# Layer 0 three graphs ahead of the heads instead of two, with the fill written as one list per engine

## The chip, the cores and the metric

One core of one Trainium2 chip runs the whole program. The metric is device time in microseconds (us) of one execution, the median over several runs. TensorE (PE) multiplies and transposes, VectorE (DVE), ScalarE (ACT) and GpSimd (POOL) work elementwise, and the sync engine (SP) issues most of the DMAs. Each engine runs its own instructions in the order written, and they meet only at semaphores.

## The reference, cut to what matters

There are 32 graphs of 256 nodes with 256 features. Each goes through two layers, each followed by a residual and a layer norm:

```python
q, k, v = x @ Wq.T + bq, x @ Wk.T + bk, x @ Wv.T + bv
p = adj * exp(q @ k.T)
x = layernorm(x + (p / p.sum(2)) @ v)            # layer 0
q, k, v = per_head(x @ Wq1.T + bq1), ...          # layer 1, 8 heads of 32
s = (q @ k.T) * 32 ** -0.5 * (adj + adj)
o = softmax(s) @ v
x = layernorm(x + o @ Wo1.T + bo1)
```

All data are float32. The kernel gets float32 quality out of a faster format by splitting an operand into a rounded part (`_hi`) and a remainder (`_lo`) and multiplying three times (hi·hi, hi·lo, lo·hi): one such stage of 256x256 is 12 matmuls.

## The kernel before

The work on a graph is cut into stages, and each engine has a hand-written order of them for one **round** t (`TENSOR_ORDER`, `SCALAR_ORDER`, `VECTOR_ORDER`, `GPSIMD_ORDER`, lines 54 to 94). A round works on four graphs at once. In `step` (L607 on TensorE, L770, L921, L450 and L363 on the others) `front` is t + 2 and does layer 0 (stages `w`, `s0`, `v0`, `a0` on TensorE, each 12 matmuls; `p0` the exponential, `p0m` its product with adj, `p0T` and `p0T_lo` its two parts, `h0` the residual). `mid` is t + 1 and gets its layer norm (`stats0`, `rstd0`, `norm0`, giving `x1`), its transpose `x1T` and the head inputs `q` and `k`. Graph t itself runs its eight heads: `scores:n`, `mask:n` (DVE, L902), `neg:n` (POOL, L448), `exp:n` (ACT, L761), `transpose:n` and the copy out of PSUM, both two heads behind, then `attend_first`. `tail`, graph t - 1, is finished (`attend_last`, `r`, `oT`, `y`, `h1`, `stats1`, `norm1`).

Between `k` and the heads stands SP. When both remainders of q and k are made (L393, L394), it issues 16 DMAs that lay the parts out by head (`stack`, L360); `scores:0`, `2`, `4`, `6` of the next round each wait for four of them.

`pipeline` (L310) runs rounds -3 to 0 straight, then rounds 1 to 28 as a loop of two (L313), then 29 to 32 straight. Rounds -3 to -1 are the **fill**: in them the orders are replaced by `TENSOR_FILL` and the like (lines 100 to 119), which also hold the preparation of the weights (`setup:...`): a product of two layer-0 weights `m0`, and the hi and lo parts of the others (ACT L749, DVE L866). SP loads layer 0's constants, then per graph xT, adjT and x (L363 to L384), then layer 1's weights and biases, ten small loads of bias columns among them (L345 to L353). TensorE starts with 24 transposes of the identity (`keep_warm`, L537).

PSUM has three work banks; `a0` uses two of them, so `w` of the next graph waits for `h0` (L629), and `scores:0` of the first graph waits for `out_bias`, which was made in its bank (L612).

## Time and profile before

| | us |
|---|---|
| median of 3 runs (697.68 to 699.71) | 698.77 |
| the profiled execution's own time | 697.9 |
| its span in the trace | 695.8 |
| PE busy | 667.0 (96%) |
| DVE busy | 604.8 (87%) |
| ACT busy | 564.5 (81%) |
| POOL busy | 401.0 (58%) |

The profiled execution took 697.9 us, 0.87 us under the median; its span, from the first to the last instruction, is 695.8 us, and 2.1 us lie around it. A row of the timeline reads: start, duration, engine, line, operation, result<-inputs, count, and in brackets how long the engine had stood idle before and what ended that. Matmuls are pipelined, so a stage's cost is read from the start of one to the start of the next.

### The profile page before, as it was taken

To read this page: it belongs to the slowest core of one execution; us is meant where nothing else is said; L and a number is where in the kernel's file an instruction comes from. 1 tells how busy PE (TensorE), PEld (TensorE's weight loads), DVE (VectorE), ACT (ScalarE), POOL (GpSimd) and SP (SyncE) were. 2 spreads that over 40 slices of the span, in tenths; PEclk is the share of its full clock that TensorE was granted. 3 is DMA by queue.
4 is the path that set the end of the run, shared out by engine and by line. 5 is a ranking of instruction groups with operands and counts; after the bars stand their busy time and mean duration, and the time that the engine had idled before them with its cause. 6 is when DMAs were issued, how large, how long until landed. Compare 5 with 4: busy or idle time off the path is not lost.

```text
span 695.8 us, 22108 instructions
## 1 busy us (share of the span) xinstructions
PE 667.0 (96%) x5952; PEld 611.3 (88%) x5952; DVE 604.8 (87%) x2165; ACT 564.5 (81%) x1678; POOL 401.0 (58%) x773
## 2 busy tenths in 40 slices
PE   7679999999999999999999999999999999999985
PEld 7568999999999999999999999999999999999863
DVE  2588999999999999999999999999999999999863
ACT  2448988888898888888888888898888888888882
POOL 1144666666566566656666665666566556666442
PEclk9999999999999999999999999999999999999998
DMA  7165666667666666766566677666667766664550
GB/s 226 46 175 138 165 168 160 165 182 196 158 156 165 161 165 174 196 169 154 153 173 165 167 196 180 152 162 162 164 163 193 190 150 162 163 163 121 139 137 32
DMA packets 88166, 111.46 MB, mean 160 GB/s; under 512 B 12368, under 2 KB 55376, under 8 KB 88144
## 3 DMA queue, kind: packets, MB, share of 16 engines
q1 hardware_dynamic: 87328, 110.67, 61.8%
q10 hardware_dynamic: 816, 0.53, 0.2%
q8 instruction: 10, 0.16, 0.1%
q14 instruction: 12, 0.10, 0.1%
HBM read 35.66 MB, written 8.39 MB: 63 GB/s over the span
## 4 chain that ended last, share of the span: by engine, by line
PE 89%; SPq 3%; DVE 3%; issue 1%; ACT 1%; DMA 1%; POOL 1%; POOLq 0%; DVEq 0%; ACTq 0%
PE work L523 51%; PE pT_ps L532 16%; PE score_ps L620 9%; PE oT_ps L603 9%; PE work L532 2%; PE work L679 2%; SPq L360 1%; DVE masked L902 1%; DMA bk_col<-in_L_gnn_bk 1%; ACT probs L761 0%; SPq L353 0%; SPq L347 0%; DMA stacks<-parts 0%; PE pT_ps L540 0%; POOL rstd L428 0%
## 5 line engine op out<-in xcount | busy, mean ns | idle before, releaser
L761 ACT ACTIVATE probs<-masked,neg_max 128x256 f32<-128x256 f32 x512 | 256.2, 504 | 46.6 <-POOL neg_max L448 42.4
L902 DVE CUSTOM_DVE_ANT_0 masked<-score_ps,adj_heads 128x256 f32<-128x256 f32 x512 | 192.7, 414 | 4.1 <-PE score_ps L620 1.5
L448 POOL TENSOR_SCALAR neg_max<-row_max 128x2 f32<-128x2 f32 x256 | 62.3, 247 | 164.7 <-DVE row_max L902 159.4
L532 PE MATMUL pT_ps<-ident,probs 128*128 128x128 f32 x1024 | 155.7, 275 | 1.1 <-ACT probs L761 0.9
L532 PEld LDWEIGHTS pT_ps<-ident,probs 128*128 128x128 f32 x1024 | 117.4, 141 | 15.0 <-ACT probs L761 11.8
L768 ACT COPY pT<-pT_ps 128x512 f32<-128x512 f32 x192 | 111.1, 580 | 21.8 <-PE pT_ps L532 21.5
L620 PE MATMUL score_ps<-stacks 128*128 128x256 f32 x512 | 113.4, 303 | 3.2 <-DMA stacks<-parts 2.9
L761 ACT ACTIVATION_READ_ACCUMULATOR probs<-masked,neg_max 128x1 f32 x512 | 97.5, 190 | 0.0
L620 PEld LDWEIGHTS score_ps<-stacks 128*128 128x128 f32 x512 | 77.4, 189 | 16.8 <-issue 12.3
L603 PE MATMUL oT_ps<-pT,v 128*32 128x256 f32 x1024 | 68.8, 386 | 1.3 <-ACT pT L768 1.3
L460 POOL TENSOR_TENSOR p0T_lo<-p0m,p0T_hi 128x512 fp32r<-128x512 f32 x32 | 41.3, 1291 | 33.5 <-ACT p0T_hi L828 33.5
L909 DVE COPY pT<-pT_ps 128x512 f32<-128x512 f32 x64 | 44.0, 688 | 12.4 <-PE pT_ps L532 12.4
L493 POOL TENSOR_TENSOR x_plus<-x,out_bias 128x256 f32<-128x256 f32 x64 | 51.6, 827 | 0.0
L455 POOL TENSOR_TENSOR xT_lo<-xT,xT_hi 128x512 fp32r<-128x512 f32 x32 | 41.0, 1283 | 17.9 <-ACT xT_hi L778 17.9
L428 POOL TENSOR_TENSOR rstd<-var_eps,minus_half 128x2 f32<-128x2 f32 x64 | 44.7, 698 | 5.3
L915 DVE BATCH_NORM_STATS2 stats<-h 128x6 f32<-128x256 f32 x128 | 47.7, 414 | 0.0
L523 PE MATMUL work<-v_hi,p0T_hi 128*128 128x258 f32 x128 | 39.5, 308 | 7.3 <-POOL p0T_lo L460 3.8
L469 POOL TENSOR_TENSOR x_plus<-x,bv_row 128x256 f32<-128x256 f32 x64 | 46.3, 744 | 0.0
L603 PEld LDWEIGHTS oT_ps<-pT,v 128*32 128x32 f32 x1024 | 26.7, 109 | 22.1 <-issue 5.0
L485 POOL TENSOR_TENSOR oT_lo<-oT_sb,oT_hi 128x512 fp32r<-128x512 f32 x31 | 39.8, 1285 | 10.7 <-ACT oT_hi L837 10.7
L902 DVE DVE_READ_ACCUMULATOR2_ANT row_max<- 128x1 f32 x512 | 41.9, 82 | 0.0
L1025 DVE TENSOR_SCALAR x<-h,mean_var,rstd 128x256 f32<-128x256 f32 x64 | 23.5, 410 | 20.5 <-POOL rstd L428 20.5
...
## 6 DMA issues: line engine op xcount, KB each, us to landing
stacks<-parts SPq DMA_DIRECT2D x512, 128.0 KB, 2.5
...
```

The lines of the kernel that those rows point to most:

```text
L428: nc.gpsimd.tensor_tensor(rstd[i][:], var_eps[i][:], minus_half[:], ALU.pow).then_inc(rstd_done[i], 1)
L448: nc.gpsimd.tensor_scalar(neg_max[:, h, :], row_max[:, h, :], -SCALE, 0.0, ALU.mult, ALU.add).then_inc(neg_max_done, 1)
L469: last = nc.gpsimd.tensor_tensor(x_plus[:, c, :], x_sb[front.parity][:, c, :], bv0_row[:], ALU.add)
L493: last = nc.gpsimd.tensor_tensor(x1_plus[t.parity][:, c, :], x1[t.parity][:, c, :], out_bias[:], ALU.add)
L523: mm = nc.tensor.matmul(dst, left, right, start=(n == 0), stop=(n == len(terms) - 1))
L532: mm = nc.tensor.transpose(dst[:, a, c * P:(c + 1) * P], src[:, c, a * P:(a + 1) * P], ident[:])
L603: mm = nc.tensor.matmul(oT_ps[HD * r:HD * r + HD, group, :], v1_sb[g.parity][:, k, h * HD:(h + 1) * HD], pT_sb[h][:, k, :], start=(k == 0) ...
L620: mm = nc.tensor.matmul(score_ps[s % 2][:, c, :], stacks[t.parity][:, 0, s, c * P:(c + 1) * P], stacks[t.parity][:, 1, s, :], start=True, ...
L761: nc.scalar.activation(probs[h % RING][:, c, :], masked[h % RING][:, c, :], ACT.Exp, bias=neg_max[:, h, c:c + 1], scale=SCALE, accum_out=r ...
L768: nc.scalar.copy(pT_sb[h][:], pT_ps[h % 2][:]).then_inc(pT_by_act, 1)
L902: nc.vector.tensor_tensor_reduce(masked[h % RING][:, c, :], score_ps[h % 2][:, c, :], adj_heads[g.parity][:, c, :], 1.0, LOWEST, ALU.mult, ...
L915: nc.vector.bn_stats(stats[i][:, c, :], h[:, c, :]).then_inc(stats_done[i], 1)
```

## The change

The front of a round becomes graph t + 3 (`AHEAD = 3`). The layer norm of layer 0 is made for graph t + 2 (`previous`), a round earlier than before in relation to the heads. The steady orders are rewritten. The loop still holds two rounds but now rounds 3 to 26; rounds 0 to 2 and 27 to 32 are straight. The fill becomes one list per engine, SP included, with the number of a graph behind each stage. Three graphs go through layer 0 there, in other PSUM banks than later (`a0` in the transposes' banks, `x1T` of graph 0 in `oT_ps`, its `q` and `k` in the scores' banks). The remainders of the four layer-1 weights go from DVE to POOL. The bias columns come as one array `bias_columns` in one DMA, laid out outside the kernel. The 24 first transposes stay, and two groups of six are added to the fill.

```diff
+UNROLL = 2
 TENSOR_ORDER = """
-scores:0 transpose:0 v1 w
-scores:1 transpose:1
-scores:2 x1T transpose:2 attend_last
+transpose:0
+scores:0 v1 w
+scores:1 transpose:1 x1T
+scores:2 transpose:2 attend_last
 scores:3 q r
-scores:4 s0
-scores:5 transpose:3 k
-scores:6 transpose:4 v0 transpose:5 y
+scores:4 transpose:3 s0
+scores:5 k transpose:4 transpose:5
+scores:6 v0 y
 scores:7 attend_first transpose:6 a0 transpose:7
...
 VECTOR_ORDER = """
-mask:0 copy:0 stats0 v1 norm0 rsum
-mask:1 w x1T copy:1
-mask:2 copy:2
-mask:3 rows oT
-mask:4 copy:3 q
-mask:5 copy:4 p0m k copy:5
-mask:6 h1 v0 copy:6 stats1
-mask:7 copy:7 h0
+copy:0 copy:1
+mask:0 stats0 rsum v1
+mask:1 w x1T
+mask:2
+mask:3 copy:2 rows q copy:3 oT norm0 copy:4
+mask:4
+mask:5 p0m copy:5 copy:6 k
+mask:6 h1 copy:7 v0 stats1
+mask:7 h0
...
 GPSIMD_ORDER = """
-neg:0 rstd0
-neg:1 rsum_wide
-neg:2
-neg:3 x1_plus x_plus oT_lo
-neg:4
-neg:5 p0T_lo
+neg:0 rsum_wide
+neg:1
+neg:2 x1_plus
+neg:3 rstd0 oT_lo
+neg:4 x_plus p0T_lo
+neg:5
 neg:6 xT_lo rstd1
 neg:7 norm1
...
+LO_BY_POOL = ("wq1", "wk1", "wv1", "wo1")
+AHEAD = 3
-TENSOR_FILL = {
-    -3: "setup:m0 setup:w_bias",
-    -2: "setup:keys w s0 v0 a0",
-    -1: "w setup:out_bias x1T q s0 k v0 a0",
-}
+TENSOR_FILL = """
+setup:m0 setup:w_bias w:0 setup:keys s0:0 v0:0 w:1 warm a0:0 s0:1 w:2 v0:1 x1T:0 s0:2 v0:2 a0:1 q:0 k:0 setup:out_bias
+warm a0:2
+"""
+VECTOR_FILL = """
+setup:m0 setup:w_bias w:0 setup:keys rows:0 setup:wv0 p0m:0 rows:1 v0:0 w:1 h0:0 stats0:0 p0m:1 norm0:0 w:2 rows:2 v0:1
+x1T:0 p0m:2 h0:1 stats0:1 q:0 k:0 setup:out_bias norm0:1 v0:2 h0:2
+"""
+GPSIMD_FILL = """
+xT_lo:0 xT_lo:1 x_plus:0 p0T_lo:0 xT_lo:2 rstd0:0 setup:wq1 setup:wk1 p0T_lo:1 x_plus:1 setup:wv1 rstd0:1 xT_lo:3
+p0T_lo:2 x_plus:2 setup:wo1
+"""
+SYNC_FILL = """
+load:0 wv0 bv0 load_x:0 load:1 layer1 load_x:1 load:2 load_x:2 load:3 load_adj:0 load_x:3 stack:0
+"""
...
-        FIRST_LOOPED, PAIRS = 1, (B - 4) // 2
+        FIRST_LOOPED, LOOPS = 3, (B - AHEAD - 4) // UNROLL
...
-        LAYER1_LOADS = 6 + 2 * PER_GROUP
+        LAYER1_LOADS = 5
...
-                front, mid, tail = t + 2, t + 1, t + (-1)
+                coming, front, mid, tail = t + (AHEAD + 1), t + AHEAD, t + 1, t + (-1)
+                previous = front + (-1)
...
                 def mid_x1T():
+                    if not first(mid):
+                        pe.wait_ge(h0_done, previous.count(C))
...
                 def mid_stats():
-                    row_stats(0, mid, h0, h0_done)
+                    row_stats(0, previous, h0, h0_done)
```

Three places show how the instructions move. The first is ScalarE in the fill, from the first rounding of graph 0's input on (`xT_hi`); `p` is stage `p0`, and `wq_hi`, `wk_hi` are the rounded parts of layer-1 weights. Before:

```order
L778 CAST xT_hi<-xT 128x512
L749 CAST m_hi<-work 128x256 x2
L749 CAST wv_hi<-wv_sb 128x256 x2
L784 ACTIVATE w_hi<-work,w_bias 128x256 x2
L749 CAST wq_hi<-wq_sb 128x4x2x32 x2
L822 ACTIVATE p<-work,row_bias 128x256 x2
L749 CAST wk_hi<-wk_sb 128x4x2x32 x2
L828 CAST p0T_hi<-p0m 128x512
```

After:

```order
L866 CAST xT_hi<-xT 128x512
L834 CAST m_hi<-work 128x256 x2
L866 CAST xT_hi<-xT 128x512
L834 CAST wv_hi<-wv_sb 128x256 x2
L874 ACTIVATE w_hi<-work,w_bias 128x256 x2
L912 ACTIVATE p<-work,row_bias 128x256 x2
L918 CAST p0T_hi<-p0m 128x512
L880 CAST v_hi<-work 128x2x256
L834 CAST wq_hi<-wq_sb 128x4x2x32 x2
```

The exponential of graph 0 no longer stands behind a layer-1 weight, and a second `xT_hi` stands ahead of the first weights.

The second is VectorE in a round, between `mask:0` and the remainder of `x1T`; the row `x_0<-h,mean_var,rstd` is `norm0`, which waits for POOL's `rstd0`. Before:

```order
L915 BN_STATS stats<-h 128x6 x2
L919 BN_AGGR mean_var<-stats 128x2 x2
L952 COPY v_1<-work 128x512
L1025 TENSOR_SCALAR x_0<-h,mean_var,rstd 128x256 x2
L926 RECIPROCAL rsum<-row_sum 128x16
```

After, the start and the place to which `norm0` went (behind `oT_sb`, ahead of `mask:4`):

```order
L1004 BN_STATS stats<-h 128x6 x2
L1008 BN_AGGR mean_var<-stats 128x2 x2
L1016 RECIPROCAL rsum<-row_sum 128x16
L1042 COPY v_1<-work 128x512
```

```order
L1029 ISA row_dot 128x1
L1034 TENSOR_SCALAR row_bias<-row_dot,key_const 128x2
L978 SCALAR_TENSOR_TENSOR parts<-work,columns,parts 128x256 x2
L1055 TENSOR_TENSOR oT_sb<-oT_ps,r_sb 128x512
L1115 TENSOR_SCALAR x_1<-h,mean_var,rstd 128x256 x2
```

`norm0` left the way to the remainder of `x1T` and now stands ahead of `mask:4` and of the remainder of k.

The third is TensorE in round 31, the last with heads, from `scores:4` to the first matmul of `y` (`work2<-wo1_hi,oT_hi`). Before:

```order
L620 MATMUL score_ps0<-stacks1 128x256 x2
L620 MATMUL score_ps1<-stacks1 128x256 x2
L532 MATMUL pT_ps1<-ident,probs1 128x128 x4
L620 MATMUL score_ps0<-stacks1 128x256 x2
L532 MATMUL pT_ps0<-ident,probs2 128x128 x4
L532 MATMUL pT_ps1<-ident,probs3 128x128 x4
L523 MATMUL work2<-wo1_hi,oT_hi 128x256
```

After:

```order
L686 MATMUL score_ps0<-stacks1 128x256 x2
L586 MATMUL pT_ps1<-ident,probs1 128x128 x4
L686 MATMUL score_ps1<-stacks1 128x256 x2
L586 MATMUL pT_ps0<-ident,probs2 128x128 x4
L586 MATMUL pT_ps1<-ident,probs3 128x128 x4
L686 MATMUL score_ps0<-stacks1 128x256 x2
L577 MATMUL work2<-wo1_hi,oT_hi 128x256
```

The transposes of heads 2 and 3 went ahead of `scores:6`, so `y` follows `scores:6` at once.

## Rows read from the trace of the kernel before

**Rows 1.** Windows: stretch, length, each engine's busy us, granted clock, DMA share, GB/s.

```profile
303.00:323.50 20.50, 20.50 (x189) 18.84 (x187) 18.97 (x71) 17.50 (x52) 12.84 (x25) 1.00 0.66 168
```

**Rows 2.** Timeline, PE: the first scores of rounds 0, 1, 2, 29 and 31.

```profile
41.72 0.47 PE L620 MATMUL score_ps<-stacks 128*128 128x256 f32 x2
60.83 0.49 PE L620 MATMUL score_ps<-stacks 128*128 128x256 f32 x2
81.17 0.49 PE L620 MATMUL score_ps<-stacks 128*128 128x256 f32 x2
626.11 0.49 PE L620 MATMUL score_ps<-stacks 128*128 128x256 f32 x2
664.13 0.51 PE L620 MATMUL score_ps<-stacks 128*128 128x256 f32 x2 [1.31 <-DMA stacks<-parts]
```

**Rows 3.** Timeline of the fill and round 0, several engines.

```profile
16.06 0.28 PE L523 MATMUL work<-xT_hi,w_lo 128*128 128x256 f32 x1
17.39 0.71 ACT L749 CAST wq_hi<-wq_sb 128x256 fp32r<-128x256 f32 x2 [3.79 <-DMA bk_col<-in_L_gnn_bk]
18.00 0.83 ACT L822 ACTIVATE p<-work,row_bias 128x256 f32<-128x256 f32 x2
21.78 0.55 PE L523 MATMUL work<-v_hi,p0T_hi 128*128 128x258 f32 x1 [3.82 <-POOL p0T_lo L460]
24.73 0.23 DVE L1006 RECIPROCAL rsum<-work 128x1 f32<-128x1 f32 x2 [3.25 <-PE work L523]
28.55 0.76 PE L532 MATMUL work<-ident,x 128*128 128x128 f32 x4
34.99 0.28 PE L523 MATMUL work<-x1T_hi,wk_lo 128*128 128x256 f32 x1
37.12 10.39 SPq L360 DMA_DIRECT2D stacks<-parts  x16
46.32 0.76 PE L532 MATMUL work<-ident,x 128*128 128x128 f32 x4 [0.80 <-DVE x L1025]
48.71 0.38 PE L523 MATMUL work<-x1T_hi,wq_hi 128*128 128x256 f32 x1 [0.89 <-DVE x1T_lo L883]
```

**Rows 4.** The chain that ended last: one stage of 12 matmuls (start, us, what).

```profile
92.40 1.42 PE work L523 x12
```

**Rows 5.** Windows: `a0` of graph 0 in the fill, and the middle of round 31.

```profile
21.70:24.50 2.80, 2.72 (x12) 2.65 (x12) 0.00 (x0) 0.10 (x1) 1.16 (x1) 0.50 0.56 192
672.00:677.00 5.00, 4.12 (x22) 4.12 (x23) 2.43 (x13) 3.56 (x12) 1.82 (x5) 0.66 0.21 64
```

**Rows 6.** Timeline, rounds 12 and 13: SP's stack, first scores, `norm0`, `x1T_lo`, `q`.

```profile
298.15 10.23 SPq L360 DMA_DIRECT2D stacks<-parts  x16
303.17 0.49 PE L620 MATMUL score_ps<-stacks 128*128 128x256 f32 x2
307.11 0.73 DVE L1025 TENSOR_SCALAR x<-h,mean_var,rstd 128x256 f32<-128x256 f32 x2 [0.70 <-POOL rstd L428]
309.34 0.68 DVE L883 TENSOR_TENSOR x1T_lo<-work,x1T_hi 128x512 fp32r<-128x512 f32 x1
310.15 0.38 PE L523 MATMUL work<-x1T_hi,wq_hi 128*128 128x256 f32 x1
```

**Rows 7.** Timeline, rounds 30 and 31: PE's wait for x1, the last stack, TensorE behind `scores:6`.

```profile
650.46 0.76 PE L532 MATMUL work<-ident,x 128*128 128x128 f32 x4 [1.01 <-DVE x L1025]
659.77 11.22 SPq L360 DMA_DIRECT2D stacks<-parts  x16
673.24 1.91 PE L532 MATMUL pT_ps<-ident,probs 128*128 128x128 f32 x8
674.80 0.56 PE L523 MATMUL work<-wo_hi,oT_hi 128*128 128x256 f32 x1
```

**Rows 8.** Line views: DVE's `p0m` (ns min/median/max), POOL's `xT_lo` (busy us, mean ns).

```profile
L972 DVE TENSOR_TENSOR p0m<-p,adj_front x32: 692/1250/1342, 18.9 to 638.9; 128x512 f32<-128x512 f32 x32
L455 POOL TENSOR_TENSOR xT_lo<-xT,xT_hi 128x512 fp32r<-128x512 f32 x32 | 41.0, 1283 | 17.9 <-ACT xT_hi L778 17.9
```

More of the change, by code:

```diff
@@ L403, in step, with load_value, load_value_bias @@
                     sp.dma_start(out[tail.index].rearrange("(c p) d -> p c d", p=P), out_sb[tail.parity][:]).then_inc(out_stored[tail.parity], 16)
+                stages = {"load": (coming, load), "load_x": (coming, load_nodes), "load_adj": (mid, load_heads), "stack": (mid, stack_mid),
+                          "store": (tail, store)}
+                for name in order:
+                    if stages[name][0].valid:
+                        stages[name][1]()
+            def load_value():
+                sp.dma_start(natural["wv0"][:], by_chunks(wv0)).then_inc(value_landed, 16)
+            def load_value_bias():
+                sp.dma_start(bv0_row[:], bv0.rearrange("(a d) -> a d", a=1).to_broadcast([P, D])).then_inc(bv0_landed, 16)
+            once = {"layer1": load_layer1, "wv0": load_value, "bv0": load_value_bias}
+            sp.dma_start(natural["wq0"][:], by_chunks(wq0)).then_inc(folded_landed, 16)
+            for item in SYNC_FILL.split():
+                name, _, n = item.partition(":")
+                if name in once:
+                    once[name]()
+                else:
+                    step(Graph(0, int(n) - STAGE_GRAPH[name]), (name,))
             pipeline(sp, step)
@@ L420, in _, with setup @@
             pool.wait_ge(consts_made, 5)
+            def setup(name):
+                pool.wait_ge(setup_hi, SPLIT.index(name) + 1)
+                for a in range(C):
+                    last = nc.gpsimd.tensor_tensor(by_parts(name, w_lo[name][:, a, :]), by_heads(name, natural[name][:, a, :]),
+                                                   by_parts(name, f32(w_hi[name][:, a, :])), ALU.subtract)
+                last.then_inc(layer1_lo_done, 1)
             def inverse_deviation(i, g):
@@ L627, in front_w @@
                     pe.wait_ge(xT_lo_done, front.count())
-                    if mid.started:
-                        pe.wait_ge(h0_done, mid.count(C))
+                    if previous.started:
+                        pe.wait_ge(w_lo_done, previous.count(C))
+                    if not filling(front):
+                        pe.wait_ge(h0_done, previous.count(C))
                     for a in range(C):
@@ L635, in mid_x1T @@
                 def mid_x1T():
-                    transposes(x1T_ps, x1[mid.parity], lambda c: pe.wait_ge(x1_done, mid.count(C, c + 1))).then_inc(x1T_full, 1)
+                    if not first(mid):
+                        pe.wait_ge(h0_done, previous.count(C))
+                    if (tail + (-1)).started:
+                        pe.wait_ge(h1_done, (tail + (-1)).count(C))
+                    if first(mid):
+                        oT_ps_users.add("x1T")
+                    transposes(x1T_ps(mid), x1[mid.ring], lambda c: pe.wait_ge(x1_done, mid.count(C, c + 1))).then_inc(x1T_full, 1)
                 def front_v0():
@@ L657, in front_s0 @@
                     pe.wait_ge(w_lo_done, front.count(C))
-                    if mid.started:
+                    if not filling(front):
                         pe.wait_ge(x1T_lo_done, mid.count())
+                    elif previous.started:
+                        pe.wait_ge(p0_done, previous.count(C))
                     for c in range(C):
@@ L685, in heads_v1 @@
                     wait_setup(pe, t, "wv1")
-                    if tail.started:
-                        pe.wait_ge(k_lo_done, t.count(C))
+                    pe.wait_ge(k_lo_done, t.count(C))
+                    if first(t):
+                        pe.wait_ge(v0_lo_done, AHEAD)
                     for a in range(C):
@@ L782, in front_w @@
                     act.wait_ge(w_full, front.count())
+                    if previous.started:
+                        act.wait_ge(s0_full, previous.count())
                     for a in range(C):
```

330 lines of the change are left out of this document (180 added, 150 removed).

## The prediction

> **What bounds the kernel now.** I read the windows first. In a stretch of the loop TensorE is busy for all of it (20.50 of 20.50 us, at a full granted clock), while VectorE has 18.97, ScalarE 17.50 and GpSimd 12.84 [rows 1]. The waits of TensorE between 60 and 640 us came back empty. So the loop is bound by TensorE, and no reordering can make its rounds shorter than its own work. What TensorE loses lies at the two ends, and I cut the span there by the first scores of a round [rows 2]: the fill up to 41.72, round 0 up to 60.83 (19.11 us), 28 rounds up to 626.11 (565.28 us, 20.19 each), rounds 29 and 30 up to 664.13 (38.02 us), and from there to 695.8 the last round with heads and the drain (31.67 us). The total of matmul work stays the same in the change but for some more identity transposes, so each part of the forecast is idle or slow time of TensorE that goes or comes.
>
> **Part 1: the fill and round 0.** In the fill graph 0 runs through a chain. Its exponential `p0` could have begun when the scores before it were done, at 16.06 + 0.28 = 16.3 us, but ScalarE stood 3.79 us in front of the cast of `wq`, which waited for the last of the small bias loads, and `p0` began at 18.00 [rows 3]. In the new order on ScalarE `p0` of graph 0 has no layer-1 weight ahead of it: 1.6 us earlier, 16.4. From `p0` to `a0` the chain took 21.78 - 18.00 = 3.78 us, so `a0` begins at 20.2; what TensorE does in between now (`w` of graph 1, six transposes) ends before that. `a0` itself took 24.73 - 21.78 = 2.95 us to its consumer, at a granted clock of 0.50 (the 1.2 GHz level), after TensorE had stood 3.82 us [rows 3, 5]. At the full clock a stage of 12 is 1.42 us [rows 4], plus about 0.3 to the consumer: 21.9. From there to `x1T` 28.55 - 24.73 = 3.82: 25.8.
>
> Then comes the price. Ahead of `q` of graph 0 the new list sets `s0` and `v0` of graph 2 and `a0` of graph 1, 3 x 1.42 = 4.3 us, and about 0.9 for remainders that come late from GpSimd and VectorE: `q` at 31.4 and the last matmul of `k` at 34.2 (31.4 + 2 x 1.42), where it started at 34.99 [rows 3]. Stack and scores follow: 37.12 - 34.99 = 2.13 to the stack, at 36.3, and 664.13 - 659.77 = 4.36 from the start of a stack to the scores that wait for it [rows 2, 7]: 40.7 against 41.72. `a0` of graph 2 lies in that wait. In round 0 TensorE waited 0.80 us for x1 and 0.89 for the remainder of x1T [rows 3]; x1 of graph 1 is now made in the fill, so the first goes, and of the second I leave 0.6, since `w` still holds it up: 19.11 - 1.1 = 18.0. Round 1 begins at 58.7 instead of 60.83. I take **-2.0 us**. Bounds: the longest wait of the fill list, GpSimd's. It gets the remainders of four weights, priced at one `xT_lo` of as many elements, 1.28 us each [rows 8]; two of them stand ahead of the remainder on which `a0` of graph 1 waits. At twice that price the chain is 2.6 us longer. On the other side, if all waits of 0.9 go and round 0 loses the 0.6 as well, it is 1.5 us more: from +0.6 to -3.5. That the third front moves out of round 29 is counted in part 3.
>
> **Part 2: the 28 full rounds.** The two rounds of the loop differ: 60.83 to 81.17 is 20.34 us [rows 2], and since two make 40.38, the other takes 20.04. Where the 0.3 lies: in the longer one `norm0` stands on VectorE 0.70 us for GpSimd's `rstd0`, with the mask, `w`'s remainder and `x1T`'s remainder behind it. That remainder ended at 309.34 + 0.68 = 310.02, and `q` started at 310.15 [rows 6]. The new order takes `norm0` out of this place and needs its result only a round later. So both kinds should come near 20.05; I take 20.10. 28 x 20.10 = 562.8, **-2.5 us**. Blocks on TensorE are merely exchanged, and each run of transposes is still followed by something else as often as before, so I cost that exchange at nothing (what hides it is nothing: it is the same work). What is late next is the stack: before, it began 5.02 us ahead of the scores it feeds (298.15 to 303.17), of which it needs 4.36, so 0.66 us to spare. `norm0` (0.73) now lies on VectorE ahead of the remainder of k; `k` itself comes about 0.35 us earlier behind the scores, since the transposes that followed `scores:0` now precede it. About 0.3 us to spare is left: enough, but little. Bounds: 28 x 20.04 (-4.2) and rounds at 20.45, the slack overdrawn by 0.4 (+7.3).
>
> **Part 3: rounds 29 and 30.** They took 38.02 us: 20.04 for the full one and 17.98 for round 30, which had no front any more. Both are now without a front. The four stages left out are 4 x 1.42 = 5.7 us, so TensorE's work would allow 14.3 us; round 30 did not get there, since `x1T` waited 1.01 us for x1 and at the end the scores waited 1.31 for the stack [rows 2, 7]. What ends last there is k, its remainder, the stack, the scores. x1 now comes a round earlier, so the 1.01 us and about 0.25 behind it go: 16.7. Round 29 still has one `norm0` on VectorE ahead of the stack: 17.0. Sum 33.7, **-4.3 us**. Bounds: 2 x 17.98 (-2.1), and 2 x 16.0, where VectorE's share before the stack shrinks too (-6.0).
>
> **Part 4: the last round and the drain.** Behind `scores:6` of round 31, which waits for the last part of the stack, stood eight transposes from 673.24, and `y` began at 674.80; then `scores:7`, the last mask, the last exponential. TensorE ran there at a granted clock of 0.66 [rows 5, 7]. Now those transposes go ahead, into the wait. `y` and all behind it come 674.80 - 673.24 = 1.56 us earlier, and a little more if the clock stays up: **-1.8 us**. Bounds: 0, if the last exponential is held by something else, and -2.4.
>
> **Sum.** 2.0 + 2.5 + 4.3 + 1.8 = 10.6 us off the profiled execution's 697.9: 687.3. The median of the runs lies 0.87 above that execution, so I predict **688.2 us**.
>
> **A page that speaks against it.** `p0m` on VectorE, with both inputs in SBUF, took 692 ns at its fastest and 1250 at the median; GpSimd was at work beside the latter [rows 8]. The sum takes this stretching, 0.56 us, as it already is in the rounds, and finds it off the chain in the fill. The Trainium skill, "SBUF — State Buffer", section "Who interferes with whom", says more: a VectorE instruction with two SBUF inputs and a GpSimd one that reads SBUF exclude each other, and the second is blocked until the first has ended. By that rule the four remainders on GpSimd could hold VectorE in the fill for their whole length, and the time would be that of rival (c), where the rows alone give 688.2. The trace agrees that there is a delay (692 against 1250 ns) and doesn't show that a whole instruction is waited for.
>
> **The rivals.**
> (a) *The stack becomes the bound of the loop.* The 0.3 us to spare in part 2 is an estimate from rows of another order. Each 0.1 us beyond it costs 28 x 0.1 = 2.8 us. At rounds of 20.35: 688.2 + 28 x 0.25 = 695.2. For it: VectorE has the 18.97 us and gets one more thing ahead of k's remainder. Against it: the 0.66 us to spare before.
> (b) *Slower: `norm0` blocks the masks.* `norm0` now stands ahead of `mask:4` on VectorE, and its `rstd0` on GpSimd behind `x1_plus` and `neg:3`. If GpSimd is late, `mask:4` is late, and `scores:6`, which needs its buffer, stops TensorE in every round. By the durations I count 1.8 us to spare there. It decides from rounds of 20.55 on: then 28 x 0.36 = 10.1 us are lost against 8.1 us won in the other parts, 2 us slower. At 20.7 it is 688.2 + 28 x 0.6 = 705. For it: `norm0` waited in every round before. Against it: `rstd0` gets a quarter of a round more.
> (c) *The fill gains nothing*: GpSimd's four remainders hold VectorE and the transposed products. 4 x 1.28 = 5.1 us in all; fully on the chain, 688.2 + 5.1 = 693.3. For it: the rows of `p0m`. Against it: only two of them stand ahead of anything that graph 0 needs.
> (d) *The change doesn't shorten the end*: the front-less rounds stay at 17.98 and the last exponential is held by ScalarE: 688.2 + 2.2 + 1.8 = 692.2.
>
> **How the numbers follow.** About 0.3% (2.1 us) is what a measurement of this kernel can tell from no change. Forecast, 683 to 691.5: 0.60. (a), 691.5 to 702: 0.14. (b), above 701: 0.08. (c): 0.13. (d): 0.05. Faster is all of the forecast, (c) and (d), and nine hundredths of (a): 0.87. Within 0.3% are four hundredths of (a), 0.04; slower are (b) and the last hundredth of (a), 0.09. The range goes from 683 to 697, which leaves out (b), the worst of (a) and the bounds of all parts on the good side at once.
>
> **What would show it.** Right: TensorE's first scores at about 40.7, 58.7, 621.5 and 655, no wait of TensorE inside the loop, both rounds of the loop alike at 20.1, no wait for x1 in round 30, and `y` of round 31 right behind `scores:6`. Wrong: a wait for the stack or for `row_max` on TensorE in every round, rounds above 20.2, or first scores of round 0 later than 42.

## The result and the profile after

The changed kernel takes **694.83 us** (median of 5 runs, 693.37 to 695.83) against 698.77 us: ratio 0.9934, 95% interval 0.9913 to 0.9955. It is faster, and inside the range, but by 3.9 us instead of the 10.6 of the sum. Its profiled execution took 694.9 us with a span of 692.7. Cut by TensorE's first scores as in [rows 2]:

| part | before | forecast | after |
|---|---|---|---|
| fill, up to the scores of round 0 | 41.72 | 40.7 | 44.53 |
| round 0 | 19.11 | 18.0 | 20.14 |
| 28 full rounds | 565.28 | 562.8 | 559.65 |
| rounds 29 and 30 | 38.02 | 33.7 | 38.68 |
| last round and drain | 31.67 | 29.9 | 29.7 |

Timeline of the changed kernel, TensorE, the first scores of rounds 0, 1, 29, 30 and 31:

```profile
44.53 0.80 PE L686 MATMUL score_ps<-stacks 128*128 128x256 f32 x2
64.67 0.50 PE L686 MATMUL score_ps<-stacks 128*128 128x256 f32 x2
...
624.32 0.48 PE L686 MATMUL score_ps<-stacks 128*128 128x256 f32 x2
642.77 0.50 PE L686 MATMUL score_ps<-stacks 128*128 128x256 f32 x2 [0.90 <-DMA stacks<-parts]
663.00 0.50 PE L686 MATMUL score_ps<-stacks 128*128 128x256 f32 x2 [2.32 <-DMA stacks<-parts]
```

The parts sum to +3.84 - 5.63 + 0.66 - 1.97 = -3.1 us, the difference of the spans. The full rounds gained more than forecast, the last round what was forecast; the fill and the rounds without a front lost. A stretch of the loop (windows) answers to [rows 1]: TensorE is still busy all the time, at the full clock (the column before the last two):

```profile
205.00:305.00 100.00, 100.00 (x923) 92.66 (x922) 90.35 (x336) 86.92 (x262) 62.87 (x121) 1.00 0.69 171
```

**The fill.** The first chain went as forecast (`x1T` of graph 0 at 26.32 us against 25.8). Then VectorE fell behind. Its timeline, with `norm0` of graph 0 (L1115), the second row dot of graph 2 (L1029), the remainder of v0 of graph 1 and that of x1T of graph 0:

```profile
25.46 1.55 DVE L1115 TENSOR_SCALAR x<-h,mean_var,rstd 128x256 f32<-128x256 f32 x2 [0.61 <-POOL rstd L480]
...
28.50 1.49 DVE L1029 CUSTOM_DVE_ANT_0 scratch<-x,key_row 128x256 f32<-128x256 f32 x1
...
30.51 0.68 DVE L972 TENSOR_TENSOR v_lo<-work,v_hi 128x512 fp32r<-128x512 f32 x1
31.11 0.68 DVE L972 TENSOR_TENSOR x1T_lo<-oT_ps,x1T_hi 128x512 fp32r<-128x512 f32 x1
```

The same stretch on GpSimd:

```profile
25.39 1.47 POOL L470 TENSOR_TENSOR wq_lo<-wq_sb,wq_hi 128x256 fp32r<-128x256 f32 x2
...
28.24 1.47 POOL L513 TENSOR_TENSOR p0T_lo<-p0m,p0T_hi 128x512 fp32r<-128x512 f32 x1
29.67 1.59 POOL L522 TENSOR_TENSOR x_plus<-x,bv_row 128x256 f32<-128x256 f32 x2
```

`norm0` took 1.55 us beside `wq_lo`, where a pair took 0.73 before [rows 6]; a row dot took 0.42 elsewhere in this fill and 1.49 beside `p0T_lo`, ending 0.28 us behind it. The remainders of v0 and x1T, with one input in PSUM, took 0.68 beside `x_plus`, unstretched. Then TensorE (the first matmul of `v0` of graph 2, the first of q of graph 0, and the two waits ahead of `a0` of graph 2) and SP's stack:

```profile
31.33 0.36 PE L577 MATMUL work<-wv_hi,xT_hi 128*128 128x256 f32 x1 [1.80 <-DVE v_lo L972]
...
34.29 0.28 PE L577 MATMUL score_ps<-x1T_hi,wq_hi 128*128 128x256 f32 x1
...
39.55 0.85 PE L594 MATMUL oT_ps<-ident 128*128 128x128 f32 x6 [1.40 <-DVE out_bias L967]
41.77 0.58 PE L577 MATMUL pT_ps<-v_hi,p0T_hi 128*128 128x258 f32 x1 [1.38 <-DVE v_lo L972]
```

```profile
39.14 11.23 SPq L376 DMA_DIRECT2D stacks<-parts  x16
```

TensorE stood 1.80 us for v0's remainder; behind that it went on without a stop to q, for which x1T's own remainder was ready at 31.79. q comes 2.9 us later than forecast, the stack 2.8. The scores then came 44.53 - 39.14 = 5.39 us behind the start of the stack instead of 4.36, another 1.0. Two things ended there together. The fourth DMA of the stack, for which `scores:0` waits, was issued at 41.22 and took 3.3 us to land (DMA view: count, KB, median us to landing), and between the stack's start and that landing one packet came in on q8, a queue that brings instructions (packets, MB, share):

```profile
stacks<-parts SPq DMA_DIRECT2D x1, 128.0 KB, 3.3
```

```profile
q8 instruction: 1, 0.02, 1.1%
```

And `a0` of graph 2 ran from 41.77 to the scores at a granted clock of 0.50, the 1.2 GHz level, as the window from 42 to 44 us has it:

```profile
42.00:44.00 2.00, 2.00 (x10) 2.00 (x11) 0.00 (x0) 0.00 (x0) 1.08 (x2) 0.50 0.57 122
```

Run 9 below has the same fill and tells the two apart. Its stack started at 39.05, `a0` ran at the full clock, and the scores came no earlier; they waited for the stack:

```profile
41.67 0.39 PE L577 MATMUL pT_ps<-v_hi,p0T_hi 128*128 128x258 f32 x1 [1.37 <-DVE v_lo L972]
44.42 0.51 PE L686 MATMUL score_ps<-stacks 128*128 128x256 f32 x2 [1.04 <-DMA stacks<-parts]
```

So the low clock did not delay the scores here. It did lengthen round 0: windows over round 0 of the changed kernel, and of run 5, which has the same fill (length, and the clock in the column before the last two):

```profile
44.53:64.67 20.14, 18.73 (x150) 17.40 (x149) 16.60 (x62) 14.04 (x44) 8.38 (x16) 0.92 0.65 156
```

```profile
46.16:64.83 18.67, 17.25 (x149) 15.94 (x149) 15.45 (x58) 14.03 (x44) 8.37 (x16) 1.00 0.70 169
```

**The rounds without a front.** ScalarE's parts of q around 632 and 651 us:

```profile
632.58 0.84 ACT L895 ACTIVATE parts<-work,columns 128x256 fp32r<-128x256 f32 x2 [1.28 <-DMA stacks<-parts]
...
651.41 0.84 ACT L895 ACTIVATE parts<-work,columns 128x256 fp32r<-128x256 f32 x2 [1.77 <-DMA stacks<-parts]
```

and TensorE, which waits with k for `r_sb`, ScalarE's copy behind them (1.02 us in round 30):

```profile
634.04 0.35 PE L577 MATMUL work<-x1T_hi,wk_hi 128*128 128x256 f32 x1 [1.79 <-ACT r_sb L904]
```

`parts` is one buffer. ScalarE may write q of the next graph into it only when all 16 DMAs of the stack before have landed. So these rounds run in a circle: stack, landing, q, `r`, k, its remainder, next stack. The wait stands in the code of both kernels; the prediction overlooked it.

Part of round 30's 20.23 us is something else. Its stack started at 657.19 and the scores came 5.81 us later; in run 1, with the same round, it was 4.40. The chain that ended last (start, us, what) has the landing of the fourth DMA in the changed kernel and in run 1:

```profile
659.12 3.84 DMA stacks<-parts
```

```profile
657.93 2.44 DMA stacks<-parts
```

In the changed kernel a packet of q8 came in there, at 659.89, and in run 1 only behind the landing. Rounds 29 and 30 took 37.05 us in run 1 and 36.87 in run 2, which do not touch them.

### The profile page after: what moved, and what is told of

It is laid out like the page before. It is cut to its first block, busy times and chain, and to the rows that moved or that the text cites. A ratio compares the mean times of both kernels' runs of the same rounds, so it can differ in the third digit from the quotient of the medians.

```text
span 692.7 us, 22138 instructions
## 1 busy us (share of the span) xinstructions
PE 664.3 (96%) x5964; PEld 608.5 (88%) x5964; DVE 587.4 (85%) x2157; ACT 562.8 (81%) x1678; POOL 405.3 (59%) x781
## 4 chain that ended last, share of the span: by engine, by line
PE 84%; DVE 5%; SPq 3%; DMA 3%; issue 2%; ACT 2%; POOL 0%; POOLq 0%; DVEq 0%; ACTq 0%
PE work L577 47%; PE pT_ps L586 15%; PE score_ps L686 9%; PE oT_ps L670 8%; SPq L376 3%; PE work L761 2%; PE work L586 2%; DMA stacks<-parts 1%; DMA xT<-in_xT 1%; DVE masked L991 1%; PE pT_ps L577 1%; DVE scratch L1029 1%; DVE parts L978 0%; DVE x L1115 0%; DVE w_lo L978 0%
## 5 line engine op out<-in xcount | busy, mean ns | idle before, releaser
L991 DVE CUSTOM_DVE_ANT_0 masked<-score_ps,adj_heads 128x256 f32<-128x256 f32 x512 | 193.3, 420 | 35.6 <-PE score_ps L686 29.9
L586 PE MATMUL pT_ps<-ident,probs 128*128 128x128 f32 x1024 | 145.9, 274 | 2.9 <-ACT pT L853 1.9
L853 ACT COPY pT<-pT_ps 128x512 f32<-128x512 f32 x192 | 111.8, 584 | 31.4 <-PE pT_ps L586 31.1
L500 POOL TENSOR_SCALAR neg_max<-row_max 128x2 f32<-128x2 f32 x256 | 64.7, 258 | 121.4 <-DVE row_max L991 113.9
L586 PEld LDWEIGHTS pT_ps<-ident,probs 128*128 128x128 f32 x1024 | 114.9, 141 | 18.1 <-ACT probs L846 10.1
L686 PE MATMUL score_ps<-stacks 128*128 128x256 f32 x512 | 117.0, 310 | 4.2 <-DMA stacks<-parts 4.2
L846 ACT ACTIVATION_READ_ACCUMULATOR probs<-masked,neg_max 128x1 f32 x512 | 101.0, 197 | 0.0
L978 DVE SCALAR_TENSOR_TENSOR parts<-work,columns,parts 128x256 fp32r<-128x256 f32 x124 | 53.9, 476 | 4.2 <-ACT parts L895 4.2
L478 POOL TENSOR_SCALAR var_eps<-mean_var 128x2 f32<-128x2 f32 x64 | 14.5, 226 | 54.3 <-DVE mean_var L1008 51.9
L1082 DVE TENSOR_TENSOR h<-work,x_plus 128x256 f32<-128x256 f32 x64 | 24.2, 420 | 25.9 <-PE work L577 25.9
L546 POOL TENSOR_TENSOR x_plus<-x,out_bias 128x256 f32<-128x256 f32 x64 | 45.8, 737 | 0.0
```

The lines of the kernel that those rows point to most:

```text
L500: nc.gpsimd.tensor_scalar(neg_max[:, h, :], row_max[:, h, :], -SCALE, 0.0, ALU.mult, ALU.add).then_inc(neg_max_done, 1)
L546: last = nc.gpsimd.tensor_tensor(x1_plus[t.parity][:, c, :], x1[t.ring][:, c, :], out_bias[:], ALU.add)
L586: mm = nc.tensor.transpose(dst[:, a, c * P:(c + 1) * P], src[:, c, a * P:(a + 1) * P], ident[:])
L686: mm = nc.tensor.matmul(score_ps[s % 2][:, c, :], stacks[t.parity][:, 0, s, c * P:(c + 1) * P], stacks[t.parity][:, 1, s, :], start=True, ...
L846: nc.scalar.activation(probs[h % RING][:, c, :], masked[h % RING][:, c, :], ACT.Exp, bias=neg_max[:, h, c:c + 1], scale=SCALE, accum_out=r ...
L853: nc.scalar.copy(pT_sb[h][:], pT_ps[h % 2][:]).then_inc(pT_by_act, 1)
```

## The experiments

All edits are to the changed kernel. Start times of a fill shift by up to 0.8 us from one execution to the next (by the start of `p0m` of graph 1: 24.15 us in the changed kernel); where two fills are compared, that shift is taken out. More than that varies, though: in the seven traces with the changed fill (the changed kernel and runs 5 and 7 to 11) the scores of round 0 came 20.0 to 22.1 us behind that `p0m`, and round 0 took 18.67 to 20.86 us where its own order is the changed kernel's too. One trace's microsecond says little by itself.

The landing of the first stack is part of it. In those seven traces and in run 3 a packet of q8 began 1.3 to 2.8 us behind the stack's start, and its first four DMAs had landed 5.0 to 6.0 us behind that start. In runs 1, 2, 4 and 6 and in the kernel before no such packet began in that time, and they had landed after 4.4 to 4.5. That the packet is the cause is not shown: no run moved it alone.

**1. Remainders on VectorE.**

```diff
-LO_BY_POOL = ("wq1", "wk1", "wv1", "wo1")
+LO_BY_POOL = ()
...
 VECTOR_FILL = """
-setup:m0 setup:w_bias w:0 setup:keys rows:0 setup:wv0 p0m:0 rows:1 v0:0 w:1 h0:0 stats0:0 p0m:1 norm0:0 w:2 rows:2 v0:1
-x1T:0 p0m:2 h0:1 stats0:1 q:0 k:0 setup:out_bias norm0:1 v0:2 h0:2
+setup:m0 setup:w_bias w:0 setup:keys rows:0 setup:wv0 p0m:0 rows:1 v0:0 w:1 h0:0 stats0:0 p0m:1 setup:wq1 norm0:0 w:2 rows:2 v0:1
+x1T:0 setup:wk1 p0m:2 setup:wv1 h0:1 stats0:1 q:0 k:0 setup:wo1 setup:out_bias norm0:1 v0:2 h0:2
```

> The changed kernel with the four layer-1 remainders made on VectorE in the fill (0.88 us a pair by w_lo) and none on GpSimd. Theory (GpSimd's operations stretch VectorE's in the fill: norm0 of graph 0 took 1.55 us beside wq_lo where it takes 0.73, the row dots 0.85 and 1.49 beside wk_lo and p0T_lo): norm0 of graph 0 falls back to about 0.8, the remainder of x1T comes 0.5 to 1.5 us earlier, and the stretches that are left are those beside p0T_lo and x_plus; first scores of round 0 at 43 to 44 instead of 44.53, time 693.5 to 694.5. Rival 1 (what holds graph 0 is only the work of graphs 1 and 2 queued ahead of it, by number): VectorE's ops keep their short times but it has 3.5 us more to do, first scores at 45 to 47, time 695 to 697. Rival 2 (the durations have another cause than GpSimd): norm0 stays at 1.5 us and the scores come at 46 or later.

694.84 us (ratio to before 0.9945, 0.9928 to 0.9962): no difference to the changed kernel. VectorE:

```profile
25.52 0.74 DVE L1115 TENSOR_SCALAR x<-h,mean_var,rstd 128x256 f32<-128x256 f32 x2
...
38.17 2.06 DVE L955 TENSOR_TENSOR wo_lo<-wo_sb,wo_hi 128x256 fp32r<-128x256 f32 x2 [0.24 <-ACT wo_hi L834]
```

The theory's durations were right: `norm0` back at 0.74, the remainder of x1T (29.96) and the stack (38.00) 1.2 us earlier. Its end was wrong: scores at 44.68. `wo_lo`, stretched to 2.06 us beside GpSimd's `p0T_lo` and `x_plus`, now held `out_bias`, TensorE stood 3.71 us for it, and `a0` of graph 2 ran at half the clock again. The stack's first four DMAs had landed 2.2 us before the scores. So here TensorE's own queue held them; in the changed kernel the stack did as well.

**2. `out_bias` behind.**

```diff
 # TENSOR_FILL
-q:0 k:0 setup:out_bias warm a0:2
+q:0 k:0 warm setup:out_bias a0:2
 # VECTOR_FILL
-k:0 setup:out_bias norm0:1 v0:2 h0:2
+k:0 v0:2 setup:out_bias norm0:1 h0:2
```

> The changed kernel with one small exchange at the end of the fill: VectorE makes v0's remainder of graph 2 first, then out_bias and norm0 of graph 1; TensorE's six warm-up transposes stand ahead of out_bias instead of behind it. GpSimd keeps its four remainders. Theory, formed after the run with the remainders on VectorE (there k's remainder came 1.14 us earlier and the scores of round 0 0.15 later): scores:0 is held by TensorE's own queue, where the transposes wait for out_bias (1.40 us) and a0 of graph 2 for v0's remainder (1.38 us) and then runs at half the clock. Then a0 of graph 2 begins at 40.3 to 40.8 instead of 41.77, the scores at 43.3 to 43.7, where the stack (39.14) allows them, round 0 loses up to 1 us as well; time 693 to 694. Rival (the stack holds the scores, as in the sum of the prediction): they stay at 44.3 to 44.7, and the time at 694.8.

TensorE, `a0` of graph 2 and the first scores:

```profile
40.02 0.39 PE L577 MATMUL pT_ps<-v_hi,p0T_hi 128*128 128x258 f32 x1 [1.74 <-DVE v_lo L972]
43.09 0.50 PE L686 MATMUL score_ps<-stacks 128*128 128x256 f32 x2 [1.36 <-DMA stacks<-parts]
```

`a0` came 1.25 us earlier, the shift taken out, and ran at the full clock; the scores came 0.9 earlier and waited for the stack. The theory is not shown by that. With the old order and the full clock the scores came no earlier (run 9), and the 0.9 us are the stack's landing: the scores came 4.48 us behind its start instead of 5.39. The chain has the landing of the fourth DMA:

```profile
40.69 2.35 DMA stacks<-parts
```

Whether the exchange or chance kept the q8 packet out of this stretch stays open. Round 0 took 18.68 us, as it did in run 5 without the exchange (18.67). The median of six runs is 693.92 us, and its interval (0.9918 to 0.9960) overlaps the changed kernel's.

**3. Two remainders one place earlier on GpSimd.**

```diff
 # GPSIMD_FILL
-p0T_lo:0 xT_lo:2 rstd0:0 setup:wq1 setup:wk1 p0T_lo:1
+p0T_lo:0 setup:wq1 xT_lo:2 setup:wk1 rstd0:0 p0T_lo:1
```

> The changed kernel with the remainders of wq and wk one place earlier on GpSimd, each into idle time (behind p0T_lo of graph 0 and behind xT_lo of graph 2), ahead of rstd0; nothing else. Theory (GpSimd's operations stretch VectorE's that read SBUF, but TensorE's queue behind out_bias holds scores:0): norm0 of graph 0 falls from 1.55 to 0.75 us and the stack comes 0.5 to 1.2 us earlier than 39.14, the scores of round 0 only 0 to 0.5 earlier than 44.53. Rival (the stretching itself holds scores:0): scores as much earlier as the stack. Second rival (VectorE is stretched by something else): norm0 stays at 1.5.

```profile
24.75 0.74 DVE L1115 TENSOR_SCALAR x<-h,mean_var,rstd 128x256 f32<-128x256 f32 x2 [0.61 <-POOL rstd L480]
...
26.53 1.55 DVE L1029 CUSTOM_DVE_ANT_0 scratch<-x,key_row 128x256 f32<-128x256 f32 x1
```

`norm0` fell to 0.74; the row dot beside `p0T_lo` stayed at 1.55. Stack at 37.22, scores at 42.83: without the shift of 0.7, 1.2 and 1.0 us earlier. That is the rival's answer: the stretching held the stack, and the scores came with it, 5.61 us behind its start here and 5.39 in the changed kernel. The one time is 690.92 us.

**4. q and k of graph 0 first.**

```diff
 TENSOR_FILL = """
-setup:m0 setup:w_bias w:0 setup:keys s0:0 v0:0 w:1 warm a0:0 s0:1 w:2 v0:1 x1T:0 s0:2 v0:2 a0:1 q:0 k:0 setup:out_bias
-warm a0:2
+setup:m0 setup:w_bias w:0 setup:keys s0:0 v0:0 w:1 warm a0:0 s0:1 w:2 v0:1 x1T:0 s0:2 q:0 k:0 v0:2 a0:1 warm
+setup:out_bias a0:2
...
-xT:3 q:0 k:0 p0T:2 setup:wo1 v0:2
+q:0 k:0 xT:3 v0:2 p0T:2 setup:wo1
...
-x1T:0 p0m:2 h0:1 stats0:1 q:0 k:0 setup:out_bias norm0:1 v0:2 h0:2
+rows:2 q:0 p0m:2 k:0 h0:1 stats0:1 v0:2 setup:out_bias norm0:1 h0:2
```

The second pair is ScalarE, the third VectorE, whose line ahead now ends `w:2 v0:1 x1T:0` instead of `w:2 rows:2 v0:1`. GpSimd's list is that of run 3, with `xT_lo:3 p0T_lo:2` ahead of `rstd0:1`.

> The changed kernel with the fill's lists in another order: q and k of graph 0 ahead of v0 of graph 2 and a0 of graph 1 on TensorE; x1T's remainder ahead of the row dots of graph 2 on VectorE; on GpSimd the remainders of wq and wk one place earlier, into its idle time before rstd0; and the exchange of the run with out_bias behind. The same work. Theory (graph 0's chain is held by what was put ahead of it, and by GpSimd's remainders only because they run beside it): norm0 of graph 0 0.75 us instead of 1.55, q's first matmul at 29 to 30 instead of 34.29, the stack at 34 to 35 instead of 39.14, the scores at 38.6 to 40.5 instead of 44.53; time 689.5 to 692. Rival 1 (the queue only shifts: a0 of graph 2 and its remainders now come later and hold the scores): scores at 42 to 44, 692.5 to 694.5. Rival 2 (round 0 gives it back, since its x1 of graph 1 and w of graph 3 come later): scores early, but round 1 at 63.5 or later.

**689.02 us** (ratio 0.9864, 0.9832 to 0.9896). SP's stack:

```profile
33.88 10.39 SPq L376 DMA_DIRECT2D stacks<-parts  x16
```

x1T's remainder was made from 27.20 us on, q began at 28.11, the scores came at 38.37: 5.7 us earlier than in the changed kernel, the shift taken out, all at the full clock. 4.8 of it is the stack's start, 0.9 its landing (4.49 us to the scores). Round 0 took 19.10 us, within what the changed fill has, so rival 2 did not come. Three fronts ahead in the fill are worth it if graph 0's chain does not stand behind them.

**5. Two buffers `parts`.**

```diff
-parts = sb("parts", [4, GROUPS, N], F32R)
+parts = [sb(f"parts{i}", [4, GROUPS, N], F32R) for i in range(2)]    # by mid.parity
 # ScalarE, mid_q
-pm = mid + (-1)
+pm = mid + (-2)
```

> The changed kernel with two buffers `parts`, by the parity of the graph, so that ScalarE's part of q waits for the stack of two graphs before instead of the one before. Theory (rounds without a front are bound by the circle q, k, stack, landing of all 16 DMAs, q of the next graph: in round 29 and 30 ScalarE's q waited 1.28 us for the last stack and TensorE's k 1.79 and 1.02 us behind it): rounds 29 and 30 fall from 18.45 + 20.23 = 38.68 to 33 to 36 us, TensorE's waits for r_sb before k vanish, the loop stays at 19.98; time 690 to 692.5. Rival (the length of k, remainder, stack and scores after one another binds, with a free buffer too): 38 to 39 us as before, time 694.9. Second rival: the stack of the next graph begins earlier but its DMAs then stand in SP's queue ahead of others, and the loop gets longer: rounds above 20.05.

**690.75 us** (0.9895, 0.9857 to 0.9933). ScalarE's q, and the first scores of rounds 30 and 31:

```profile
631.16 0.81 ACT L895 ACTIVATE parts<-work,columns 128x256 fp32r<-128x256 f32 x2
```

```profile
641.31 0.50 PE L686 MATMUL score_ps<-stacks 128*128 128x256 f32 x2 [0.87 <-DMA stacks<-parts]
...
658.07 0.50 PE L686 MATMUL score_ps<-stacks 128*128 128x256 f32 x2 [0.83 <-DMA stacks<-parts]
```

q waits no more, TensorE's k 0.38 us, and rounds 29 and 30 take 17.02 + 16.76 = 33.78 us instead of 38.68; the loop stays at 19.98. The theory is shown; what is left at their end is the 0.8 to 0.9 us for the stack.

**6. Both.** Edits 4 and 5 together.

> The run before together with the two buffers `parts`, a version that should beat both kernels. If the two ends are independent the gains add: round 29 and 30 at 33.8 us as with two buffers alone (against 38.68), the fill as in the run before: 685.5 to 688. If the fill gives its part back: 690 to 691.

**683.6 us** (0.9794, 0.9763 to 0.9824), 15 us below before and 11 below the changed kernel: a version that beats both, and below the 685.5 that was expected at best. Scores of round 0 at 38.81, rounds 29 and 30 in 17.02 + 16.87 us. The gains add at least: 5.8 and 4.1 us singly, 11.2 together.

**7 and 8. `norm0` back, in a loop of four graphs.** `norm0` at its old place overwrites an x1 tile that `x1_plus` of the same round still reads, so it needs four tiles, which come with a loop of four graphs. That alone is run 7.

```diff
-UNROLL = 2
+UNROLL = 4
 # run 8 also: VECTOR_ORDER  mask:0 stats0 v1 norm0 rsum   GPSIMD_ORDER  neg:0 rstd0
```

> The changed kernel with a loop of four graphs and four x1 buffers instead of two, nothing else: the control for the next run. All theories expect no difference in the rounds, 19.98 us, and a time of 694 to 696; if the length of the code or the ends of the loop count, rounds differ by more than 0.03.

> The loop of four graphs with norm0 and rstd0 at their places of before: norm0 behind mask:0 on VectorE and rstd0 behind neg:0 on GpSimd. Theory (the 0.21 us that each full round lost come from norm0, which waited 0.70 us for rstd0 with the masks and remainders behind it): rounds of 20.1 to 20.2 us again, 28 x 0.15 = 4 us more, time 698 to 700. Rival (they come from TensorE's new order of blocks, transposes ahead of scores and k ahead of transposes, or from x1 being made a round ahead): rounds stay at 19.98 to 20.03, time 694 to 696.

The control was not neutral: 706.04 us. Its rounds take 19.98 us, but at each of the five turns of the loop one takes 22.3 to 23.8. VectorE at the first turn, and the queue of instructions on the page (packets, MB, share), here and then in the changed kernel:

```profile
187.70 0.42 DVE L991 CUSTOM_DVE_ANT_0 masked<-score_ps,adj_heads 128x256 f32<-128x256 f32 x1 [2.97 <-issue]
```

```profile
q14 instruction: 73, 0.60, 0.2%
```

```profile
q14 instruction: 19, 0.15, 0.1%
```

VectorE stands 2.97 to 3.05 us at each of the five turns, at the first for nothing that the profile shows, and the other engines then wait for it. Four times as much code came in on this queue as in the changed kernel. The Trainium skill, "Runtime: NRT & Kernel Launch", section "Instruction fetch mechanics", says that a taken branch to code outside the few pages that an engine holds stops it until they are fetched; the trace agrees, with 2.3 us a turn or more. The changed kernel's loop turns as well, and none of its rounds 3 to 26 took more than 19.98.

Against that control, `norm0` back costs 0.52 us in a round (20.50 us) and 17.9 in all (723.93, one run each). It waits 0.59 us for `rstd0` again, with `w`'s and x1T's remainders behind it:

```profile
339.43 0.73 DVE L1115 TENSOR_SCALAR x<-h,mean_var,rstd 128x256 f32<-128x256 f32 x2 [0.59 <-POOL rstd L480]
```

**9. Transposes 4 and 5 behind `scores:6`, TensorE's list alone.**

```diff
-scores:5 k transpose:4 transpose:5
-scores:6 v0 y
+scores:5 k
+scores:6 transpose:4 v0 transpose:5 y
```

> The changed kernel with transposes 4 and 5 behind scores:6 again, as before, k straight behind scores:5. Theory of part 4 (the last round and drain fell from 31.67 to 29.7 because the eight transposes moved into the wait ahead of scores:6): 31 to 32 us again, the loop at 19.98, 1.3 to 2 us more: 696 to 697. Rival (the last round got shorter for another reason, the front work that is gone or the clock): 29.5 to 30 us, time 694.8. Second rival: these two also carry part of the 0.21 us that a full round lost: rounds above 20.05, 698 or more.

728.91 us (1.042, 1.0381 to 1.0459), rounds of 20.8 to 20.9 us. The second rival had named the loop, but neither this size nor this place. VectorE's copy of head 3, and SP's stack:

```profile
291.09 0.69 DVE L998 COPY pT<-pT_ps 128x512 f32<-128x512 f32 x1 [1.58 <-PE pT_ps L586]
```

```profile
292.63 10.29 SPq L376 DMA_DIRECT2D stacks<-parts  x16
```

VectorE copies head 3 ahead of k's remainder, which began at 291.70, and its transpose had moved. The stack began at 292.63, 4.38 us ahead of the scores at 297.01, which is just what a stack needs. So this is the prediction's rival (a), made by accident. In the changed kernel the stack has 5.25 us (299.25 to 304.50).

**10. The same, VectorE's list with it.** Beside the edit of run 9:

```diff
-mask:5 p0m copy:5 copy:6 k
-mask:6 h1 copy:7 v0 stats1
+mask:5 p0m k
+mask:6 copy:5 h1 copy:6 copy:7 v0 stats1
```

> As the run with transposes 4 and 5 behind scores:6 in every round, and now VectorE's list goes with it: copy:5 behind mask:6, k's remainder straight behind p0m. Theory (in that run a full round took about 20.9 us because VectorE stood 1.58 us at the copy of head 3, whose transpose had moved, with k's remainder and so the stack behind it; the exchange on TensorE itself costs nothing): rounds of 19.95 to 20.1 us again, time 694 to 697. Rival (the exchange of blocks on TensorE costs by itself): rounds of 20.5 or more, 710 or more.

697.65 us in one run, most full rounds 20.13 to 20.18: nearly all of the loss is gone, 0.17 us a round stays, so both ranges of the theory were missed by a little. In the changed kernel the eight transposes stand in one block, here in two of four. TensorE, changed kernel (the first matmuls of `v0` and `y`, behind the block and `scores:6`):

```profile
297.58 0.28 PE L577 MATMUL work<-wv_hi,xT_hi 128*128 128x256 f32 x1
...
299.01 0.28 PE L577 MATMUL work<-wo_hi,oT_hi 128*128 128x256 f32 x1
```

and here (a block, the first two matmuls of `v0`, the other block):

```profile
339.69 0.60 PE L586 MATMUL pT_ps<-ident,probs 128*128 128x128 f32 x4
340.05 0.36 PE L577 MATMUL work<-wv_hi,xT_hi 128*128 128x256 f32 x1
340.25 0.28 PE L577 MATMUL work<-wv_lo,xT_hi 128*128 128x256 f32 x1
...
341.56 0.60 PE L586 MATMUL pT_ps<-ident,probs 128*128 128x128 f32 x4
```

Counted from start to start the blocks are not dearer: 0.36 us each here, 0.79 for the one of eight (296.46 to 297.25). The stage behind a block is: its first matmul takes 0.20 us where the others take 0.12, and `v0` takes 341.56 - 340.05 = 1.51 us instead of 299.01 - 297.58 = 1.43. `y` loses as much, 2 x 0.08 = 0.16, about what is lost. That each block pays it was not tried by itself, and before had both blocks apart as well and yet took 20.08 in its shorter rounds.

The run shows one thing more. It has one buffer `parts`, and yet its rounds 29 and 30 took 629.65 to 664.38, 16.64 + 18.09 = 34.73 us: k's remainder no longer stands behind two copies on VectorE, and the stack starts earlier.

**11. The same exchange in the last round alone.**

```diff
+LAST_TENSOR_ORDER = TENSOR_ORDER.replace("transpose:4 transpose:5\nscores:6 v0 y", "\nscores:6 transpose:4 v0 transpose:5 y")
...
-            def step(t, order=TENSOR_ORDER.split()):
+            def step(t, order=None):
+                if order is None:
+                    order = (LAST_TENSOR_ORDER if final(t) else TENSOR_ORDER).split()
```

> The changed kernel with transposes 4 and 5 behind scores:6 in the last round alone (round 31), where no k and no stack of a next graph hang on them; all other rounds as changed. Theory of part 4 (the last round and drain fell from 31.67 to 29.7 because these eight transposes moved into the wait ahead of scores:6): from the first scores of round 31 to the end 31 to 31.7 us, TensorE's granted clock between scores:6 and scores:7 near 0.5 again, time 696 to 697. Rival (formed after the run with all rounds so, whose last round took 29.8 us: the gain has another source, the clock or VectorE's and ScalarE's lists): 29.5 to 30.2 us, time 694.8.

696.4 us (0.9960, 0.9942 to 0.9977; the interval touches the changed kernel's). The profiled execution was the slowest of ten, 699.36 us: the fill and rounds 29 and 30, which this edit does not touch, took longer there. The last round with the drain took only 697.2 - 668.78 = 28.4 us, with the transposes behind, less than either theory had. `scores:6` and `scores:7`:

```profile
676.75 0.51 PE L689 MATMUL score_ps<-stacks 128*128 128x256 f32 x2 [1.50 <-DMA stacks<-parts]
...
679.65 0.39 PE L689 MATMUL score_ps<-stacks 128*128 128x256 f32 x2
```

From `scores:5` to `scores:7` it is 4.90 us here (from 674.75) and 4.89 in the changed kernel (668.98 to 673.87). Runs 9 and 10, with the transposes behind as well, have 4.90 too. Their place makes no difference there. The windows of 5 us around `scores:6`, here and in the changed kernel, have the full clock (column before the last two):

```profile
675.00:680.00 5.00, 3.49 (x30) 2.95 (x30) 3.70 (x16) 4.38 (x15) 1.83 (x5) 1.00 0.35 91
```

```profile
669.00:674.00 5.00, 3.66 (x27) 3.04 (x26) 3.87 (x15) 4.33 (x15) 1.98 (x5) 1.00 0.39 100
```

## Why the prediction failed and where it was right

The time lies inside the range because the errors of the parts offset one another in part: +5.8, -3.1, +5.0 and -0.2 us, 7.5 in all, which is the 10.6 forecast less the 3.1 measured.

**Part 1 failed** (-2.0 forecast, +3.84 measured). The chain up to `x1T` was right. The first step that failed is "about 0.9 for remainders that come late from GpSimd and VectorE". `norm0`, the two row dots and the row bias of graph 2 took 1.55 + 0.85 + 1.49 + 0.56 us instead of 0.73 + 0.42 + 0.42 + 0.23: 2.65 us on VectorE ahead of the remainders of v0 and x1T. TensorE stood 1.80 us for the first of the two, and q was 2.9 us late. (The sum to q is also 0.4 us above its terms: 25.8 + 4.3 + 0.9 = 31.0, not 31.4.) The stretching had been read in `p0m` [rows 8] and set aside as off the chain, and only GpSimd's weight remainders were priced, while `p0T_lo` stretches as much. Runs 1 and 3 show it: the stack 1.2 us earlier with two remainders out of the way. The rule of the Trainium skill named in the prediction ("SBUF — State Buffer", "Who interferes with whom") fits the rows: the row dot ended only when `p0T_lo` had, and operations with an input in PSUM were left alone. So rival (c) had the mechanism. That its 693.3 is nearly the time is luck: it puts 5.1 us of remainders on the chain, two of them cost 1.2, and the rest of the miss lies elsewhere.

The second step is "4.36 from the start of a stack to the scores that wait for it", a row of round 31: here it was 5.39, as the fourth DMA landed late. "`a0` of graph 2 lies in that wait" held where the clock stayed up (run 9); in the changed kernel's own trace `a0` ran at half the clock and ended with the wait. The third is round 0: 18.0 in the forecast, 20.14 measured. 1.5 us of that is the low clock (run 5, the same fill at the full clock: 18.67), and 0.7 was missing in the forecast. The order itself was an error of plan more than of forecast: the 4.3 us of other graphs ahead of q were taken as its price, and run 4 shows that they need not be paid.

**Part 2 was right in direction and less than half in size** (-2.5 forecast, -5.63 measured, 19.98 us a round for 20.10). The rounds before were 20.08 and 20.29 in turn; the 20.04 of the forecast, its floor, was read from one pair. That the longer kind came down to the shorter, as forecast, is about 14 x 0.21 = 2.9 us. That both went 0.10 below the shorter kind, 2.8 us more, was not forecast; the step that failed is the exchange of blocks on TensorE, "I cost that exchange at nothing": with two blocks taken apart again a round takes 0.17 us more (run 10). `norm0`'s old place costs 0.52 us a round (run 8). These two do not add up to the 0.21 that a round lost, since each was taken back alone beside the rest of the new order. The slack of the stack was sized at 0.3 us and is 5.25 - 4.36 = 0.89: rivals (a) and (b) did not come.

**Part 3 failed** (-4.3 forecast, +0.66 measured), at "what ends last there is k, its remainder, the stack, the scores". The list left out that ScalarE's q waits for the landing of the stack before. Without a front a round meets this circle, and two such rounds instead of one meet it twice. With a second buffer the two rounds take 33.78 us (run 5) and 33.89 (run 6), against 33.7 in the forecast: the rest of the step was sized well. Of the 38.68 in this trace 1.4 us is the late landing of the last stack; 36.9 to 37.1 is what runs 1 and 2 took. How long the circle is depends on the order in it as well: run 10 took 34.73 with one buffer. That was not tried by itself. Rival (d), rounds left at 17.98, was too mild.

**Part 4 had the right number by luck** (-1.8 forecast, -1.97 measured). The kernel before, TensorE, `scores:6` and `scores:7` of the last round:

```profile
672.88 0.57 PE L620 MATMUL score_ps<-stacks 128*128 128x256 f32 x2 [1.55 <-DMA stacks<-parts]
...
677.11 0.40 PE L620 MATMUL score_ps<-stacks 128*128 128x256 f32 x2
```

From `scores:5` (670.38) to `scores:7` it took 6.73 us before and 4.89 after, which is nearly all of the gain; but runs 9 to 11 have 4.90 with the transposes where before had them. So the step "`y` and all behind it come 674.80 - 673.24 = 1.56 us earlier" failed. What differs is the clock: 0.66 around there before [rows 5], 1.00 after and in run 11. From `scores:6` to `scores:7`, the same work in the same order, it was 4.23 us before and 2.90 in run 11; the other 0.5 is the way to `scores:6`, 2.50 us before and 2.00 in run 11, both with a wait for the stack. Why the clock fell before stays open: TensorE had stood 1.55 us ahead of `scores:6`, and 1.50 in run 11, where it did not fall. The whole last round with its drain varies as much as the gain: 28.4 to 30.6 us in runs 1 to 8, 29.8, 31.1 and 28.4 in runs 9 to 11.
